# Score maxima: added by VectorE to each score block, instead of by a TensorE product in each block

## The edit

The spreading product is made once for each group (`spread`), into bank 6, and ScalarE copies it to SBUF (`LESS`). VectorE adds `LESS` to each score block as it takes it from PSUM to the ring (`lowered`), and the exponential then works in place. The values' products go to banks 4 and 5 by turns, the total to bank 7. ScalarE takes over the diagonal matrix of groups 1 to 3 and the scaling of the query heads 2 to 4. All eight query blocks stand ahead of the first weighing, the first score block's products ahead of the first spreading, and the later groups' spreading product behind the last values.

```diff
@@ -169,7 +169,7 @@
         c.AHEAD = far("AHEAD", [T, MASKED], F32R)
         c.ONER = far("ONER", [T, P], F32R)
         c.NM = far("NM", [T, 2, GRP])
-        c.SHIFT = far("SHIFT", [T, 2, GRP, T], F32R)
+        c.SHIFT, c.LESS = far("SHIFT", [T, GRP, T], F32R), far("LESS", [P, GT])
         c.E = far("E", [P, RING, GT])
         c.TOTAL = far("TOTAL", [P, GT])
         c.INV, c.OF = far("INV", [P, GT]), far("OF", [P, 2, GT])
...
@@ -438,13 +439,14 @@
 
 
 
-QUERY_AT = (1, 4, 6, 6, 6, 6, 6, 6, 6, 7, 7)
+QUERY_AT = (1, 5, 7, 8, 8, 8, 8, 8, 8, 8, 8)
 OUTPUT_AT = ((0, 0, 1, 2, 3, 4, 5, 6), (0, 0, 1, 2, 3, 4, 5, 6), (0, 0, 0, 0, 1, 2, 2, 2))
 
 HI_AT = ((C_AWO + 4, 1, 2), (C_AWO + 5, 1, 5), (C_AWO + 6, 2, 3), (C_AWO + 7, 2, 5))
 
 VECTOR_AT = ((), (), (1, 4), (2, 5))
 HEAD_TURN = (4, 5, 5, 6, 6)
+VALUE_BANK, TOTAL_BANK = (4, 5), 7
 SCALE = float(HD) ** -0.5
 
 
@@ -811,6 +813,34 @@
         own_variance(c, act, f"head{e}", c.SS[0:T, 0:QUAD], 1.0 / HD, 1e-6, T, QUAD)
         root(c, act, f"head{e}", T, QUAD)
 
+    def head_normed(e):
+
+        act.wait_ge(c.newton, sum(newton_steps(x) for x in ROOTS
+                                  if ROOTS[x] <= ROOTS[f"head{e}"]))
+        act.wait_ge(c.h_parts, 3 * e)
+        for h in range(QUAD):
+            cols = slice(h * HD, (h + 1) * HD)
+            ins = act.activation(c.QN[:, cols], c.PS[0:T, HEAD_BANKS[e], cols], ACT.Copy,
+                                 scale=c.ROOT[0:T, root_cols(f"head{e}", QUAD)][:, h:h + 1])
+        ins.then_inc(c.h_scaled, 1)
+
+    def shift(g):
+
+        act.wait_ge(c.maxed, GRP * g + GRP)
+        if g:
+            act.wait_ge(c.spread, g)
+        for h in range(GRP):
+            ins = act.activation(c.SHIFT[:, h, :], c.ID[0:T, 0:T], ACT.Copy,
+                                 scale=c.NM[:, g % 2, h:h + 1])
+        ins.then_inc(c.shift_made, 1)
+
+    def less(g):
+
+        act.wait_ge(c.spread, g + 1)
+        if g:
+            act.wait_ge(c.lowered, KB * g)
+        act.activation(c.LESS[:], c.PS[:, 6, 0:GT], ACT.Copy).then_inc(c.less_made, 1)
+
     def head_hi(e):
         act.wait_ge(c.h_turned, e + 1)
         src = c.PS[:, HEAD_TURN[e], 0:GT]
@@ -850,20 +880,15 @@
             head_squares(2)
         if step == C_SELF + 9:
             head_root(2)
+            head_normed(2)
         if step == C_SELF + 10:
             head_squares(3)
+            less(0)
 
     def exponential(n):
-        g, b = n // KB, n % KB
-        rows = KEY_ROWS[b]
-        act.wait_ge(c.s_raw, n + 1)
-        if n >= RING:
-
-            before = n - RING
-            act.wait_ge(c.weighed, before + 1)
-            act.wait_ge(c.totalled, (KB - 1) * (before // KB) + max(before % KB, 1))
-        act.activation(c.E[0:rows, n % RING, :], c.PS[0:rows, 2 + n % 2, 0:GT], ACT.Exp,
-                       scale=SCALE).then_inc(c.e_made, 1)
+        part = c.E[0:KEY_ROWS[n % KB], n % RING, :]
+        act.wait_ge(c.lowered, n + 1)
+        act.activation(part, part, ACT.Exp, scale=SCALE).then_inc(c.e_made, 1)
 
     def output_hi(g):
         if g in PLAIN_GROUPS:
...
@@ -896,12 +921,17 @@
                 head_squares(4)
             if b == 1 and g < 2:
                 head_root(3 + g)
+            if b == 3 and g < 2:
+                head_normed(3 + g)
+            if b == 5 and g + 1 < KV_N:
+                shift(g + 1)
             for chunk, group, at in HI_AT:
                 if (g, b) == (group, at):
                     split_hi(c, act, chunk)
+        if g + 1 < KV_N:
+            less(g + 1)
+            exponential(KB * (g + 1))
         inverse(g)
-        if g + 1 < KV_N:
-            exponential(KB * (g + 1))
     output_hi(KV_N - 1)
     split_hi(c, act, C_FFN)
     split_hi(c, act, C_FFN + 1)
@@ -1068,6 +1098,8 @@
 
     def head_scaled(e):
         refine(c, dve, f"head{e}", T, QUAD)
+        if e >= 2:
+            return
         inv = c.ROOT[0:T, root_cols(f"head{e}", QUAD)]
         dve.tensor_tensor(heads4(c.QN[:]), heads4(c.PS[0:T, HEAD_BANKS[e], :]),
                           inv.unsqueeze(2).broadcast_to([T, QUAD, HD]),
@@ -1115,14 +1147,20 @@
         dve.tensor_reduce(c.NM[:, g % 2, h:h + 1], c.PS[0:T, 6:8, 0:CUT], AX.XY, ALU.max,
                           negate=True).then_inc(c.maxed, 1)
 
-    def shift(g):
-        dve.wait_ge(c.maxed, GRP * g + GRP)
-        if g >= 2:
-            dve.wait_ge(c.s_raw, KB * (g - 1))
-        dve.tensor_tensor(c.SHIFT[:, g % 2, :, :], c.ID[0:T, 0:T].unsqueeze(1)
-                          .broadcast_to([T, GRP, T]),
-                          c.NM[:, g % 2, :].unsqueeze(2).broadcast_to([T, GRP, T]),
-                          ALU.mult).then_inc(c.shift_made, 1)
+    def lowered(n):
+
+        g, b = n // KB, n % KB
+        rows = KEY_ROWS[b]
+        dve.wait_ge(c.s_raw, n + 1)
+        if b == 0:
+            dve.wait_ge(c.less_made, g + 1)
+        if n >= RING:
+
+            before = n - RING
+            dve.wait_ge(c.weighed, before + 1)
+            dve.wait_ge(c.totalled, (KB - 1) * (before // KB) + max(before % KB, 1))
+        dve.tensor_tensor(c.E[0:rows, n % RING, :], c.PS[0:rows, 2 + n % 2, 0:GT],
+                          c.LESS[0:rows, :], ALU.add).then_inc(c.lowered, 1)
 
     def output(g):
 
@@ -1131,10 +1169,10 @@
         if g - 2 in PLAIN_GROUPS:
 
             dve.wait_ge(c.chunk_used, C_AWO + 2 * (g - 2) + 2)
-        dve.tensor_tensor(of, c.PS[:, 5, 0:GT], c.INV[:], ALU.mult).then_inc(c.inv_refined, 1)
+        dve.tensor_tensor(of, c.PS[:, TOTAL_BANK, 0:GT], c.INV[:], ALU.mult).then_inc(c.inv_refined, 1)
         dve.wait_ge(c.inv_refined, g + 1)
-        dve.scalar_tensor_tensor(out=of, in0=of, scalar=2.0, in1=c.PS[:, 4, 0:GT],
-                                 op0=ALU.subtract, op1=ALU.mult).then_inc(c.o_made, 1)
+        dve.scalar_tensor_tensor(out=of, in0=of, scalar=2.0,
+                                 in1=c.PS[:, VALUE_BANK[g % 2], 0:GT], op0=ALU.subtract, op1=ALU.mult).then_inc(c.o_made, 1)
         dve.wait_ge(c.o_made, 2 * g + 1)
         dve.scalar_tensor_tensor(out=of, in0=of, scalar=-1.0, in1=c.INV[:], op0=ALU.mult,
                                  op1=ALU.mult).then_inc(c.o_made, 1)
@@ -1168,26 +1206,35 @@
             head_scaled(2)
         if step == C_SELF + 10:
             maximum(0, 3)
-            shift(0)
+            dve.wait_ge(c.maxed, GRP)
+            dve.tensor_tensor(c.SHIFT[:], c.ID[0:T, 0:T].unsqueeze(1).broadcast_to([T, GRP, T]),
+                              c.NM[:, 0, :].unsqueeze(2).broadcast_to([T, GRP, T]),
+                              ALU.mult).then_inc(c.shift_made, 1)
             head_cos(2)
             head_sin(2)
+    lowered(0)
+    lowered(1)
     for g in range(KV_N):
         for b in range(KB):
+            if g + 1 < KV_N and 1 <= b <= GRP:
+                maximum(g + 1, b - 1)
+            if b + 2 < KB:
+                lowered(KB * g + b + 2)
             if b == 0 and g < 3:
                 head_lo(2 + g)
             if b == 1 and g:
                 output_lo(g - 1)
-            if g + 1 < KV_N and 1 <= b <= GRP:
-                maximum(g + 1, b - 1)
-            if g < 2 and b == 3:
+            if g < 2 and b == 2:
                 head_scaled(3 + g)
+            if g < 2 and b == 4:
+                head_cos(3 + g)
+            if g < 2 and b == 5:
+                head_sin(3 + g)
             if b in VECTOR_AT[g]:
                 vector_lo(c, dve, C_AWO + 2 * g + VECTOR_AT[g].index(b))
         if g + 1 < KV_N:
-            shift(g + 1)
-        if g < 2:
-            head_cos(3 + g)
-            head_sin(3 + g)
+            lowered(KB * (g + 1))
+            lowered(KB * (g + 1) + 1)
         output(g)
     output_lo(KV_N - 1)
     vector_lo(c, dve, C_FFN)
@@ -1401,7 +1448,7 @@
             pe.wait_ge(c.h_lo, 2)
         if e >= 3:
 
-            pe.wait_ge(c.maxed, GRP * (e - 1))
+            pe.wait_ge(c.less_made, e - 1)
         for h in range(QUAD):
             cols = slice(h * HD, (h + 1) * HD)
             mm = turned_sum(c, pe, c.PS[:, HEAD_TURN[e], h * T:(h + 1) * T], c.A1[:, e % 2, cols],
@@ -1413,10 +1460,14 @@
         if h == 0:
 
             pe.wait_ge(c.h_hi if g < 2 else c.h_lo, g + 2)
+            if g:
+                pe.wait_ge(c.less_made, g)
             if g == 0:
                 pe.wait_ge(c.mask_made, 7)
 
                 pe.wait_ge(c.n_lo, 3)
+            if g >= 2:
+                pe.wait_ge(c.inv_refined, g - 1)
         if GRP * g + h:
             pe.wait_ge(c.maxed, GRP * g + h)
         q = c.QTH[:, g % 2, h * T:(h + 1) * T]
@@ -1434,24 +1485,27 @@
         out = c.PS[0:rows, 2 + n % 2, 0:GT]
         if b == 0:
 
-            pe.wait_ge(c.shift_made, g + 1)
             pe.wait_ge(c.h_lo, g + 2)
         if n < 2:
 
             pe.wait_ge(c.h_scaled, 2 + n)
         else:
 
-            pe.wait_ge(c.e_made, n - 1)
-        pe.matmul(out, c.ONER[:, 0:rows], c.SHIFT[:, g % 2, :, :].rearrange("p h t -> p (h t)"),
-                  start=True, stop=False)
```

(37 more changed lines are left out.)

## What the kernel has to compute

```python
q = (x @ wq).reshape(B, L, NUM_HEADS, HEAD_DIM)      # 16 heads of 128
k = (x @ wk).reshape(B, L, NUM_KV_HEADS, HEAD_DIM)   # 4 heads
v = (x @ wv).reshape(B, L, NUM_KV_HEADS, HEAD_DIM)
...
k_full = jnp.concatenate([k_ctx, k], axis=1)         # 822 keys
v_full = jnp.concatenate([v_ctx, v], axis=1)
...
scores = jnp.einsum('blhd,bmhd->bhlm', q, k_full) * scale + mask
probs = jax.nn.softmax(scores, axis=-1)
out = jnp.einsum('bhlm,bmhd->blhd', probs, v_full)
out = out.reshape(B, L, NUM_HEADS * HEAD_DIM)
return out @ wo
```

## The kernel as it stood

| stretch, us | what runs | TensorE busy | VectorE busy | ScalarE busy |
|---|---|---|---|---|
| whole span | | 431.6 | 333.2 | 271.1 |
| 214 to 219 | last query blocks, first score blocks | 4.41 of 5 | 3.14 | 1.01 |
| 219 to 235 | group 0 | 15.93 of 16 | 11.43 | 6.89 |
| 235 to 251 | group 1 | 16.00 of 16 | 8.62 | 7.28 |
| 251 to 267 | group 2 | 16.00 of 16 | 10.76 | 7.28 |
| 267 to 284 | group 3 | 16.79 of 17 | 10.54 | 5.39 |
| 292 to 442 | feed-forward | 142.73 of 150 | 127.08 | 101.62 |

### Its profile

How to read it: one execution, slowest core, us unless ns; L and a number is a source line. 1 busy time by engine, 2 the same in 40 slices (tenths; PEclk the granted TensorE clock), 3 DMA queues, 4 the chain that set the end, 5 groups by cost and what they waited for, 6 DMA issues and landing times.

```text
span 442.2 us, 5084 instructions; the slowest of 8 cores (440.5 to 442.2 us)
## 1 busy us (share of the span) xinstructions
PE 431.6 (98%) x1978; PEld 313.7 (71%) x1978; DVE 333.2 (75%) x326; ACT 271.1 (61%) x316; POOL 33.5 (8%) x33
## 2 busy tenths in 40 slices
PE   8999999999999999999899999999999999999993
PEld 7777887777777776677676666687777777777772
DVE  1553573999699598899775666589998987987964
ACT  3552435878878974695235435269777767767751
POOL 0000000000000001000134254600000000000000
PEclk9999999999999999999999999999999999999998
DMA  7999705999999999999608263597999999999301
GB/s 224 303 323 319 247 1 176 323 327 339 345 343 343 347 328 334 332 340 346 222 0 285 70 217 125 205 330 290 331 341 324 333 341 352 345 344 317 110 1 37
DMA packets 19512, 116.74 MB, mean 264 GB/s; under 512 B 3428, under 2 KB 4012, under 8 KB 6048
## 3 DMA queue, kind: packets, MB, share of 16 engines
q1 hardware_dynamic: 19378, 116.21, 78.1%
q10 hardware_dynamic: 110, 0.20, 0.1%
HBM read 116.00 MB, written 0.41 MB: 263 GB/s over the span
## 4 chain that ended last, share of the span: by engine, by line
PE 92%; DVE 3%; DMA 2%; POOL 1%; ACT 1%; issue 0%; POOLq 0%; SPq 0%; DVEq 0%
PE PS L367 17%; PE PS L368 17%; PE PS L371 17%; PE PS L338 5%; PE PS L339 5%; PE PS L340 5%; PE PS L1237 4%; PE PS L1469 3%; PE PS L1498 3%; DMA CR<-context_dram 2%; PE PS L621 2%; POOL TOTAL L524 1%; PE PS L1445 1%; PE PS L1452 1%; PE PS L1454 1%; PE PS L1453 1%
## 5 line engine op out<-in xcount | busy, mean ns | idle before, releaser
L319 DVE TENSOR_TENSOR LO<-RAW,HI 128x2048 fp32r<-128x2048 f32 x83 | 187.2, 2284 | 15.8 <-ACT HI L312 15.8
L312 ACT ACTIVATE HI<-RAW 128x2048 fp32r<-128x2048 f32 x83 | 158.3, 1916 | 50.3 <-PE PS L371 34.6
L367 PE MATMUL PS<-HI,XH 128*100 128x512 f32 x240 | 95.6, 399 | 0.0
L368 PE MATMUL PS<-HI,XL 128*100 128x512 f32 x240 | 94.5, 394 | 0.0
L371 PE MATMUL PS<-LO,XH 128*100 128x512 f32 x204 | 55.3, 392 | 0.0
L367 PEld LDWEIGHTS PS<-HI,XH 128*100 128x100 f32 x240 | 39.5, 164 | 15.6
L368 PEld LDWEIGHTS PS<-HI,XL 128*100 128x100 f32 x240 | 39.4, 164 | 15.3
L371 PEld LDWEIGHTS PS<-LO,XH 128*100 128x100 f32 x204 | 33.5, 164 | 13.9
L319 DVE TENSOR_TENSOR MORE_LO<-MORE_RAW,HI 128x2048 fp32r<-128x2048 f32 x16 | 37.4, 2340 | 2.0 <-ACT HI L312 2.0
L312 ACT ACTIVATE HI<-MORE_RAW 128x2048 fp32r<-128x2048 f32 x16 | 30.8, 1924 | 9.3 <-PE PS L371 8.2
L865 ACT ACTIVATE E<-PS 128x400 f32<-128x400 f32 (+2 forms) x28 | 14.1, 503 | 30.2 <-PE PS L1454 30.2
(11 more groups left out here) (184 smaller groups left out, 645.2 us busy)
## 6 DMA issues: line engine op xcount, KB each, us to landing
RAW<-weights_dram SPq DMA_DIRECT2D x89, 1024.0 KB, 11.1
MORE_RAW<-weights_dram SPq DMA_DIRECT2D x16, 1024.0 KB, 9.9
CR<-context_dram SPq DMA_DIRECT2D x7, 361.0 KB, 12.7
RAW<-weights_dram SPq DMA_DIRECT2D x4, 256.0 KB, 8.0
XT<-x_t_dram SPq DMA_DIRECT2D x1, 400.0 KB, 13.9
R<-x_dram SPq DMA_DIRECT2D x1, 400.0 KB
CX<-context_dram SPq DMA_DIRECT2D x1, 328.0 KB, 13.9
DECAY<-decay_dram SPq DMA_DIRECT2D x1, 312.5 KB
```

The source lines that it names most:

```text
L312: act.activation(c.HI[:, hi_slot(chunk), :], raw, ACT.Copy).then_inc(c.w_hi, 1)
L319: dve.tensor_tensor(low, raw, c.HI[:, hi_slot(chunk), :].bitcast(F32), ALU.subtract).then_inc(c.w_lo, 1)
L367: pe.matmul(out, xh(k), wh, start=first and k == 0, stop=False, skip_group_check=True)
L368: pe.matmul(out, xl(k), wh, start=False, stop=False, skip_group_check=True)
```

## Expected

The prediction took TensorE to bound the cross attention: 443.49 less 4.3 us for spreading products, less 0.6 for moved query blocks, plus 1.0 for late additions, gives 439.6 us, range 437.8 to 441.8.

## Timing with the edit

Run time stayed within half a per cent, up by 0.47%.

The changed kernel took 445.68 us (445.15 to 446.61, 4 runs) against 443.51 us beside it: ratio 1.0047, interval 1.0035 to 1.0059. It is slower by about 2.2 us (445.68 - 443.51), where 3.9 us less were forecast. Ratios and the times given for single kernels leave out executions in which the cores of one die ran several per cent longer at a lower granted clock, as those of the kernel before do now and then too.

What follows compares the result with a forecast made beforehand.

Steps and rivals of the forecast that it cites:

- 4.9 were forecast: Cross attention: 4.3 us from spreading products made once per group, plus 0.6 us from query blocks moved into waits.
- Every product that leaves TensorE is time won: Cross attention: TensorE sets the time, so 24 spreading products of 0.18 us fewer save 4.3 us.
- the forecast 1.72: Score-block slots with a maximum: each was to shrink from 1.90 to 1.72 us.
- The price of a product, 0.18 us: Score blocks: one spreading product was said to hold TensorE for 0.18 us.
- of an addition, 0.57 us: VectorE: each of 28 new additions, one operand from PSUM, was priced at 0.57 us.
- priced at 1.40 us each: VectorE: three shifts given up were counted as 1.40 us each.
- 0.6 us won: Before the first score block: query blocks moved into waits of 0.59 and 0.61 us, 0.6 of 1.2 us counted as won.
- 1.0 us for late additions: Mostly the first group, with VectorE about as full as TensorE: a charge of 1.0 us for additions that come late.
- the sum: Whole kernel: 443.49 - 4.3 - 0.6 + 1.0 = 439.6 us.
- The forecast's strongest way to a slower kernel: 16 slots with a maximum: VectorE sets the pace, each grows 0.5 us, costing 8 us, 446.6 us; slower had chance 0.08.
- The feed-forward part keeps its length: Feed-forward part of the kernel: its time was to stay unchanged.

## Afterwards

### Why the prediction was wrong

The main cause: VectorE's 28 additions stand between each score block and its exponential. They lengthen the chain that TensorE and GpSimd wait for by 3.9 us in all (the stretch from the second head's maximum product, ahead of the first group, to the last total is 76.8 us with them and 72.9 without; without them the exponential reads PSUM again and all else stays as changed, and the whole kernel takes 439.89 us instead of 445.68), and the waits cost the slowest core another 1.6 us by TensorE's clock. Against that stand 3.6 us saved, where 4.9 were forecast. The sum, 3.9 + 1.6 - 3.6 = 1.9 us, is the measured 2.2 but for 0.3.

- "Every product that leaves TensorE is time won", since it was busy for 15.93 of 16 us. Wrong. With the 28 spreading products alone taken out of the kernel before, 3.2 us went from the stretch instead of 28 x 0.18 = 5.0, and all that the change moves, additions left out, brought 3.6 us. TensorE looked full because its work just covered other loops. In group 0, product and reduction of the maxima take turns on one pair of banks, 1.85 us a turn, while a slot (from one score block's first product to the next one's) was 1.86 to 1.90 us, so it could not shrink to the forecast 1.72; in group 3, GpSimd's sums take 11.2 us from the first to the last, and the total waits for them.
- The price of a product, 0.18 us, and of an addition, 0.57 us: right (0.566 us measured). The three diagonal matrices that VectorE gave up, priced at 1.40 us each, had taken 0.83, 0.58 and 1.40 us; since VectorE was never full, that changed nothing.
- "0.6 us won" by query blocks moved into two waits of about 0.6 us each at the start: both waits are gone, but the time is not won. With the blocks put back the stretch stayed at 76.8 us: what they fill at the start they no longer fill at the end of group 0, where TensorE waited for 1.3 us when they stood there and waits for 2.0 us now.
- "1.0 us for late additions": mis-sized, 3.9 us. The charge compared busy sums, and VectorE never became full (12.57 of 16 us). What counts is order in time. Without the additions the first maximum product made in group 1, which waits for the queries' low part on VectorE, comes 1.4 us sooner after the first one made in group 0; from the one made in group 2 to the last total it is 1.7 us less, since GpSimd's row of sums starts 0.8 us sooner and takes 10.3 instead of 11.2 us. TensorE's wait of 2.0 us at group 1 shrinks to 1.1 us and does not go, so part of it comes from the new order of the work. Moving the low part alone ahead of the output left the stretch as long (76.9 us, ratio 1.0032).
- Nothing in the sum stood for the clock. Behind the 2.0 us of wait the granted clock fell to half, 1.2 GHz, on five of eight cores, and these took 1.5 to 1.7 us more. With that wait and the one before the last total filled by constant products, and every wait for data as it was, no core fell and the kernel took 444.11 us. The Trainium skill, "TensorE: Matmul & The Clock Gate", section "HAM oscillation — how this bites in real kernels", says that a wait between two groups of products can throttle TensorE again, so that the next group starts at the low clock. The trace agrees, with starts 0.34 instead of 0.19 us apart behind the wait; but the waits described there are longer than this one of 2.0 us, which was enough on five cores, and the measurement decides.
- The forecast's strongest way to a slower kernel, at 446.6 us, named additions that queue behind VectorE's other work and hold up TensorE. That is the mechanism, and its time lies 0.9 us from the measured one, in part by luck. It placed the loss in the slots with a maximum, 0.5 us in each of 16, and had no clock in it. Those slots kept 1.86 us in group 0 and got shorter in group 1 (2.56 instead of 2.76 us); the loss sat at the group boundaries and in group 3.
- The feed-forward part keeps its length: right, 157.7 to 158.4 us from the last total to the end wherever the clock stayed full there.

### What to carry to other kernels

A busy share near 100% does not say that work taken from the engine is time won: look for the loops that its work just covers (a reduction on a single pair of banks, a row of sums on a slow engine), or take the work out alone and time it. An operation put into a chain is priced by who waits behind it at the stage's boundaries and not by how full its engine is. And filler work that is moved away from a boundary leaves a wait there that can cost more than its length, since the clock may fall behind it.

### What was not expected of the hardware

- A wait of 2.0 us on TensorE brought half clock on five of eight cores (0, 2, 4, 6, 7) and not on the others, with the same program and the same wait. With GpSimd's last sums made narrower, that wait stayed at 2.0 us, and again five cores fell, but others (0, 3, 5, 6, 7). With that wait at 1.2 us (the low part moved ahead of the output) or 1.3 us (the query blocks put back) no core fell there, but four did in each of these kernels behind the last total, after waits of 0.4 and 1.4 us that had done no harm in the changed kernel. The fall cost these cores 1.3 to 2.9 us.
- GpSimd's sum of 128 x 400 takes 1.04 us, and 2.4 to 2.9 us while VectorE makes low parts of weights (from 279.17 to 281.83 on core 6 after); with a quarter of the columns a sum took 0.39 us, but 2.28 us from 281.72 to 284.00 where VectorE made a low part from 281.48 to 283.76. The Trainium skill, "SBUF — State Buffer", section "Who interferes with whom", says that a VectorE instruction with two SBUF inputs contends with a GpSimd one that reads SBUF; the trace agrees, for the low parts have two such inputs. The page also says that a VectorE instruction with at most one SBUF input does not hold GpSimd up, outside the modes in which it takes both ports; the new addition has one input from PSUM, and beside it a sum indeed kept its length: 1.05 us from 218.83, with an addition from 218.62 to 219.19 (core 6 after).
